# Attention kernel on 8 cores: the softmax denominator inverted by one reciprocal on VectorE in place of Ln and Exp on ScalarE, with empty slots added to the list of projection steps

## Chip, cores and metric

One Trainium2 chip, all 8 NeuronCores, one program on each. The batch of 16 sequences is split, 2 sequences a core, with no traffic between cores. The metric is the device time in microseconds (us) of the slowest core.

## What is computed

One transformer layer: attention over 2048 positions with 16 heads of width 64, a residual and a layer norm, then a matmul with int8 weights whose input is quantized row by row, and a second residual and layer norm.

```python
q = (einsum(x, Wq) / 1024**0.25); kk = (einsum(x, Wk) / 1024**0.25); v = einsum(x, Wv)
att = softmax(q @ kk.T, axis=-1)            # per head, 2048 x 2048
x = layernorm(x + (att @ v) @ Wu.T + bu)
x_scale = max(amax(|x|, axis=-1), 1e-6) / 127
x_q = round(x / x_scale)                    # int8 range
y = (x_q @ weight_q.T) * x_scale * weight_scale + bias
out = layernorm(x + y)
```

## The kernel before

The helper `Sched.emit` (L45) appends an instruction to its engine's list. Each engine then plays its own list in order, and the only links between engines are the waits given at `emit`. A wait at the head of an engine's list holds everything behind it on that engine. So the order in which the Python code emits is the order of the work.

For each of the core's two sequences (`seq`) the work is:

- **Projections.** Weights and x are loaded and cast, and q, k (each 64 groups of 8 matmuls) and v are made and kept in SBUF.
- **Attention loop.** Four groups of 512 query positions (`tg`), in each 8 pairs of heads (`j`, called a block below), in each 16 key chunks of 128 (`sc`, called a step below). A step issues two score matmuls for the two heads (L519, L524, they run side by side in the array) into one of two buffers `sc_ps`, one ScalarE exponential of 128x1024 (L528), and, two steps later through the list `pending`, four matmuls of `emit_attv`: two for the output (L453, L459, accumulated in `out_pair`) and two with a matrix of ones for the denominator (L464, L469, accumulated in `den_ps`). There are two `out_pair` buffers, taken by turns, and one `den_ps`.
- **End of a block.** `emit_epi_a` is emitted behind the last step's `emit_attv`, that is in step 1 of the next block, behind that step's exponential. It inverts the denominator: Ln from `den_ps` to `dtmp` (L476), then Exp with scale -1 to `rdp` (L480), both on ScalarE. The first denominator matmul of the next block (L464, `sc == 0`, emitted in step 2) waits on the Ln through `den_free`. `emit_epi_b` multiplies the outputs by `rdp` on VectorE (L490, L495); it is emitted in step 2.
- **Projection and feed-forward of finished rows.** `p3_micros` cuts the work on 128 finished positions (`tc`, 16 a sequence, 4 for each `tg`) into 14 pieces: m1, m1b, m2, m2b (4 matmuls each of the output projection, with evacuations on VectorE), m3 (first layer norm's statistics), m3b (Ln and Exp of one column on ScalarE L330 and L333, then normalization, maximum, scale on VectorE), m4 (quantization on VectorE), m5, m5b (4 transposes each, waiting for the quantized row; evacuation L373), m6, m6b, m7 (4 matmuls each), m7a (4 matmuls, then a VectorE chain that ends in `rin` L416), and m7b (Ln and Exp of one column, L421 and L424, normalization L427, store).

When a `tg` is done, its 4 x 14 pieces are put in `p3_queue`. One piece is taken at every odd step, but in block 0 only from step 3 on: 7 slots in block 0 and 8 in each of the other 7, so 63 slots in a `tg`. Whatever is left in the queue behind the fourth `tg`, and the pieces of the fourth `tg` itself, run after the attention loop with nothing beside them; that stretch is called the tail.

```python
if sc % 2 == 1 and (j > 0 or sc >= 3) and p3_queue:
    p3_queue.pop(0)()
if len(pending) >= 2:
    pending.pop(0)()
```

Of the kernel before, what the change touches and what calls it, by code (L numbers as in the profile page):

```python
# [7 lines left out]
F32 = mybir.dt.float32  # L8
# [3 lines left out]
AF = mybir.ActivationFunctionType  # L12
# [40 lines left out]
def build_program():  # L53
    nc = bass.Bass("TRN2", target_bir_lowering=False)
# [12 lines left out]
    out = nc.dram_tensor("out", [NSEQ, T, D], F32, kind="ExternalOutput").ap()  # L67

    with ExitStack() as ctx:
        E = ctx.enter_context  # L70
# [6 lines left out]
        k_sb = E(nc.sbuf_tensor("k_sb", [128, KC * T], BF16))  # L77
        v_aug = E(nc.sbuf_tensor("v_aug", [128, NSC * 1024], BF16))
        exp_sb = [E(nc.sbuf_tensor(f"exp{i}", [128, 1024], BF16)) for i in range(4)]
        dtmp = E(nc.sbuf_tensor("dtmp", [128, 512], F32))  # L80
        out_t = E(nc.sbuf_tensor("out_t", [128, D], F32))
        rdp = E(nc.sbuf_tensor("rdp", [128, 512], F32))
        ones128 = E(nc.sbuf_tensor("ones128", [128, 64], BF16))
# [20 lines left out]
        den_ps = E(nc.psum_tensor("den_ps", [128, 512], F32))  # L104
# [22 lines left out]
        S = Sched()  # L127
# [17 lines left out]
        den_free = [0]  # L145
        rdp_free = [0]
        dtmp_free = [0]
        bank7 = [0]
        last_store = [0]
        outn_rd = [0, 0]  # L150
# [44 lines left out]
        for seq in range(NSEQ):  # L195
# [49 lines left out]
            for tc in range(NTC):  # L245
                for og in range(2):
# [3 lines left out]
                    for kc in range(KC):  # L250
                        waits = []
                        if kc == 0:
                            waits = (list(wv_ready) + list(xf_ready[1]) +
                                     [("pool", setup_pool), ("dve", p1_free[slot])])
# [5 lines left out]
                                     waits=waits)  # L260
# [3 lines left out]
                                waits=[("pe", tpe)], nosync=True)  # L264
# [6 lines left out]
            def p3_micros(tg_, tc):  # L271
                par = tg_ % 2
# [147 lines left out]
                def m7b():  # L420
# [14 lines left out]
                        waits=[("dve", tno)], sem="st")  # L435
                    last_store[0] = ts

                return [m1, m1b, m2, m2b, m3, m3b, m4, m5, m5b, m6, m6b, m7,
                        m7a, m7b]

            outn_done = [0, 0]
            p3_queue = []
# [1 line left out]
            def emit_attv(j, sc, tg, buf, te_tick):  # L444
                hA, hB = 2 * j, 2 * j + 1
                par = j % 2
                op = out_pair[par]
                wA = [("act", te_tick)]
                if sc == 0:
                    wA.append(("dve", op_free[par]))  # L450
                S.emit("tensor", lambda te, vo=1024 * sc + 64 * hA, b=buf,
                       st_=(sc == 0), sp=(sc == NSC - 1):
                       te.matmul(op[0:64, :], v_aug[:, vo:vo + 64],  # L453
                                 exp_sb[b][:, 0:512], start=st_, stop=sp,
                                 tile_position=(0, 0), skip_group_check=True),
                       waits=wA)
                S.emit("tensor", lambda te, vo=1024 * sc + 64 * hB, b=buf,
                       st_=(sc == 0), sp=(sc == NSC - 1):
                       te.matmul(op[64:128, :], v_aug[:, vo:vo + 64],  # L459
                                 exp_sb[b][:, 512:1024], start=st_, stop=sp,  # L460
                                 tile_position=(0, 64), skip_group_check=True))
                wD = [("act", den_free[0])] if sc == 0 else []
                S.emit("tensor", lambda te, b=buf, st_=(sc == 0), sp=(sc == NSC - 1):
                       te.matmul(den_ps[0:64, :], ones128[:, 0:64],  # L464
                                 exp_sb[b][:, 0:512], start=st_, stop=sp,
                                 tile_position=(0, 0), skip_group_check=True),
                       waits=wD)
                tdn = S.emit("tensor", lambda te, b=buf, st_=(sc == 0), sp=(sc == NSC - 1):
                             te.matmul(den_ps[64:128, :], ones128[:, 0:64],  # L469
                                       exp_sb[b][:, 512:1024], start=st_, stop=sp,  # L470
                                       tile_position=(0, 64), skip_group_check=True))
                attv_tick[buf] = tdn
                return tdn

            def emit_epi_a(tdn):
                tln = S.emit("scalar", lambda s_: s_.activation(  # L476
                    out=dtmp[:], in_=den_ps[:], func=AF.Ln),
                    waits=[("pe", tdn), ("act", dtmp_free[0])], nosync=True)
                den_free[0] = tln
                tre = S.emit("scalar", lambda s_: s_.activation(  # L480
                    out=rdp[:], in_=dtmp[:], func=AF.Exp, scale=-1.0),
                    waits=[("dve", rdp_free[0])])
                dtmp_free[0] = tre
                return tre

            def emit_epi_b(j, tg, tre):
                hA, hB = 2 * j, 2 * j + 1
                par = tg % 2
                opp = out_pair[j % 2]
                ttA = S.emit("vector", lambda v, h=hA, p=par: v.tensor_tensor(  # L490
                    out=outn[p][(h % 2) * 64:(h % 2) * 64 + 64,
                                512 * (h // 2):512 * (h // 2) + 512],
                    in0=opp[0:64, :], in1=rdp[0:64, :], op=ALU.mult),
                    waits=[("pe", outn_rd[par]), ("act", tre)], nosync=True)
                ttB = S.emit("vector", lambda v, h=hB, p=par: v.tensor_tensor(  # L495
                    out=outn[p][(h % 2) * 64:(h % 2) * 64 + 64,
                                512 * (h // 2):512 * (h // 2) + 512],
                    in0=opp[64:128, :], in1=rdp[64:128, :], op=ALU.mult), nosync=True)
                op_free[j % 2] = ttB
                rdp_free[0] = ttB  # L500
                if j == 7:
                    outn_done[par] = ttB
# [4 lines left out]
            for tg in range(NTG):  # L507
                for j in range(8):
                    for sc in range(NSC):
# [4 lines left out]
                        if first_att[0]:  # L514
# [6 lines left out]
                               waits=wsc)  # L521
# [7 lines left out]
                            out=exp_sb[e][:], in_=sc_ps[b][:], func=AF.Exp),  # L529
                            waits=[("pe", t2m), ("pe", attv_tick[ebuf])], nosync=True)  # L530
# [8 lines left out]
                        def deferred(j_=j, sc_=sc, tg_=tg, e_=ebuf, tk=te_):  # L539
                            tdn = emit_attv(j_, sc_, tg_, e_, tk)  # L540
                            if sc_ == NSC - 1:
                                tre = emit_epi_a(tdn)
                                pending_b[0] = (lambda jj=j_, tt=tg_, tr=tre:
                                                emit_epi_b(jj, tt, tr))
                        pending.append(deferred)

                for i in range(4):
                    p3_queue.extend(p3_micros(tg, 4 * tg + i))
# [57 lines left out]
def _get_nc():  # L606
    if "nc" not in _NC_CACHE:
        _NC_CACHE["nc"] = build_program()
    return _NC_CACHE["nc"]
# [33 lines left out]
if __name__ == "__main__":  # L643
    print("building program...")
    nc = build_program()
    print("instructions:", nc.n_instructions())
```

How the kernel before makes its waits and increments, by code:

```python
            def replay(eng_name, eng):  # L559
                own = ENG_SEM[eng_name]
                last_wait = {}
                self_serial = eng_name in ("vector", "scalar", "gpsimd")
                k = 0
                for builder, waits, sname, inc, nosync in S.ops[eng_name]:
                    if self_serial and k > 0 and not nosync:
                        eng.wait_ge(sem[own], k)
                    k += inc
                    for w_sem, val in waits:
                        if w_sem == own:
                            continue
                        if last_wait.get(w_sem, -1) >= val:
                            continue
                        eng.wait_ge(sem[w_sem], val)
                        last_wait[w_sem] = val
                    builder(eng).then_inc(sem[sname], inc)
# [3 lines left out]
            @block.sync  # L579
            def _(se):
                replay("sync", se)
                se.wait_ge(sem["st"], total_st)
```

## Time and profile before

| | |
|---|---|
| median of the runs | 2176.43 us (2175.62 to 2177.24) |
| profiled execution, its time | 2176.97 us |
| its span, the slowest of the 8 cores | 2175.4 us (the fastest core: 2164.7) |
| PE (TensorE) busy | 1639.3 us, 75% |
| ACT (ScalarE) busy | 1062.9 us, 49% |
| DVE (VectorE) busy | 785.4 us, 36% |
| DMA, mean | 41 GB/s |

Busy time is a share of the whole span, and the stages differ: the attention loops keep PE and ACT busy, the projections PE, and the tails none of them. PE's busy time counts pipelined matmuls with modelled ends, so it is no measure of PE's peak. "PEclk" in a row is the granted clock of TensorE as a share of its full 2.4 GHz.

### The profile page before, as it was taken

Reading aid. Unit: us, or ns where it says so; the run is one execution under the profiler, and the core shown is the slowest. Engines: PE = TensorE matmul, PEld = TensorE weight load, DVE = VectorE, ACT = ScalarE, POOL = GpSimd, SP = SyncE. Lnnn points to the kernel's source line nnn. Section 1 sums busy time; section 2 is a strip of 40 time slices with the busy share of each in tenths; the row PEclk is TensorE's granted clock in tenths of the full one; section 3 lists DMA queues with packets and bytes.
Section 4 is the critical chain, followed back from the end, with each engine's and each line's share of the span. In section 5 each row is a group of like instructions: output and inputs, shape, how many; then the busy total and the mean of one; then the engine's idle time right before and its main releaser. Section 6 shows DMA issues by size and latency. Waiting matters only on the chain.

```text
span 2175.4 us, 24767 instructions; the slowest of 8 cores (2164.7 to 2175.4 us)
## 1 busy us (share of the span) xinstructions
PE 1639.3 (75%) x8960; PEld 528.5 (24%) x8960; DVE 785.4 (36%) x1168; ACT 1062.9 (49%) x1281; POOL 33.6 (2%) x37
## 2 busy tenths in 40 slices
PE   0678979988888888874406779798988988888643
PEld 0233412222222222221102334222222222222111
DVE  2233410144335334435522334102443444245354
ACT  0000079867777777750000000798777767777500
POOL 0300000000000000000002000000000000000000
PEclk9989989989999999986658999899999989999765
DMA  7521000000100001001065220000010000010010
GB/s 200 158 77 48 16 25 1 1 20 20 39 20 20 20 20 31 28 20 36 22 184 154 78 61 6 22 1 1 20 39 20 20 20 20 20 39 20 20 39 29
DMA packets 26037, 89.17 MB, mean 41 GB/s; under 512 B 3008, under 2 KB 5056, under 8 KB 25920
## 3 DMA queue, kind: packets, MB, share of 16 engines
q1 hardware_dynamic: 25920, 87.60, 13.2%
q8 instruction: 75, 1.23, 0.2%
q14 instruction: 42, 0.34, 0.1%
HBM read 70.81 MB, written 16.78 MB: 40 GB/s over the span
## 4 chain that ended last, share of the span: by engine, by line
PE 48%; ACT 17%; DVE 17%; DMA 9%; issue 7%; DVEq 1%; POOL 0%; SPq 0%; ACTq 0%; POOLq 0%
ACT exp L528 14%; PE sc_ps L219 10%; PE op L453 8%; PE sc_ps L519 8%; PE p_ps L383 7%; PE den_ps L464 5%; PE p_ps L283 5%; PE sc_ps L257 5%; DMA stage<-wq 2%; DVE amx L341 2%; DMA stage<-x_fm 2%; DMA stage<-wk 2%; ACT dtmp L476 1%; DVE wslot L172 1%; DMA stage<-wv 1%
## 5 line engine op out<-in xcount | busy, mean ns | idle before, releaser
L528 ACT ACTIVATE exp<-sc_ps 128x1024 bf16<-128x1024 f32 x1024 | 971.8, 1041 | 495.5 <-PE sc_ps L524 493.2
L519 PE MATMUL sc_ps<-q_sb,k_sb 64*128 64x512 bf16 x1024 | 405.5, 396 | 66.0 <-ACT exp L528 41.4
L464 PE MATMUL den_ps<-exp,ones 128*64 128x512 bf16 x1024 | 408.2, 399 | 40.8 <-ACT dtmp L476 40.8
L453 PE MATMUL op<-exp,v_aug 128*64 128x512 bf16 x1024 | 431.3, 421 | 0.6 <-ACT exp L528 0.6
L459 PE MATMUL op<-exp,v_aug 128*64 128x512 bf16 x1024 | 431.3, 421 | 0.0
L524 PE MATMUL sc_ps<-q_sb,k_sb 64*128 64x512 bf16 x1024 | 411.6, 402 | 0.0
L469 PE MATMUL den_ps<-exp,ones 128*64 128x512 bf16 x1024 | 409.7, 400 | 0.0
L219 PE MATMUL sc_ps<-arena,wslot 128*128 128x512 bf16 x1024 | 227.8, 386 | 176.5 <-POOL arena L189 150.9
L519 PEld LDWEIGHTS sc_ps<-q_sb,k_sb 64*128 64x128 bf16 x1024 | 95.1, 93 | 513.9 <-issue 513.9
L490 DVE TENSOR_TENSOR arena<-op,rdp 64x512 bf16<-64x512 f32 x64 | 43.7, 682 | 408.6 <-ACT rdp L480 408.6
L283 PE MATMUL p_ps<-wslot,arena 128*128 128x512 bf16 x512 | 146.6, 419 | 43.2 <-DVE arena L300 21.3
L453 PEld LDWEIGHTS op<-exp,v_aug 128*64 128x64 bf16 x1024 | 110.4, 108 | 279.2 <-issue 277.3
L219 PEld LDWEIGHTS sc_ps<-arena,wslot 128*128 128x128 bf16 x1024 | 101.4, 99 | 302.8 <-issue 186.4
L383 PE MATMUL p_ps<-wslot,arena 128*128 128x512 bf16 x512 | 152.7, 434 | 15.6 <-DVE arena L394 8.0
L528 ACT ACT_TABLE_LOAD x1 | 1.3, 1283 | 285.9 <-PE sc_ps L524 285.9
L363 PE MATMUL p_ps<-ident_sb,arena 128*128 128x128 bf16 x128 | 17.3, 282 | 159.2 <-DVE arena L352 159.2
L257 PE MATMUL sc_ps<-wslot,arena 128*128 128x512 bf16 x512 | 116.3, 391 | 25.4 <-DVE v_aug L263 25.4
L464 PEld LDWEIGHTS den_ps<-exp,ones 128*64 128x64 bf16 x1024 | 115.0, 112 | 57.2 <-issue 57.2
L469 PEld LDWEIGHTS den_ps<-exp,ones 128*64 128x64 bf16 x1024 | 115.0, 112 | 0.0
L459 PEld LDWEIGHTS op<-exp,v_aug 128*64 128x64 bf16 x1024 | 110.3, 108 | 0.0
L172 DVE CAST wslot<-stage 128x1024 bf16<-128x1024 f32 (+1 forms) x80 | 54.8, 692 | 137.9 <-DMA stage<-wq 43.3
L421 ACT ACTIVATE rln<-rin 128x1 f32<-128x1 f32 x32 | 6.5, 203 | 193.9 <-DVE rin L416 193.9
(46 smaller groups left out, 1099.6 us busy)
## 6 DMA issues: line engine op xcount, KB each, us to landing
stage<-x_fm SPq DMA_DIRECT2D x32, 512.0 KB, 4.6
xres<-x_tm SPq DMA_DIRECT2D x32, 512.0 KB, 4.4
out<-out_t SPq DMA_DIRECT2D x32, 512.0 KB, 2.9
stage<-wq SPq DMA_DIRECT2D x16, 512.0 KB, 4.7
stage<-wk SPq DMA_DIRECT2D x16, 512.0 KB, 4.5
stage<-wv SPq DMA_DIRECT2D x16, 512.0 KB, 4.1
stage<-wu SPq DMA_DIRECT2D x16, 512.0 KB, 4.6
stage<-w SPq DMA_DIRECT2D x16, 128.0 KB, 2.1
```

Source lines behind the costliest of these rows:

```text
L172: g.tensor_copy(out=wslot[sl][:, o:o + D], in_=s_),
L219: te.matmul(p, wslot[sl][:, wo:wo + 128], x_fmb[:, xo:xo + 512], start=st_, stop=sp),
L257: te.matmul(p, x_fmb[:, xo:xo + 128], wslot[0][:, wo:wo + 512], start=st_, stop=sp),
L283: te.matmul(p3_ps[:], outn[p][:, oo:oo + 128], wslot[1][:, wo:wo + 512], start=st_, stop=sp),
L383: te.matmul(p3_ps[:], xqT_v[:, xo:xo + 128], wslot[0][:, wo:wo + 512], start=st_, stop=sp),
L453: te.matmul(op[0:64, :], v_aug[:, vo:vo + 64], exp_sb[b][:, 0:512], start=st_, stop=sp, tile_position=(0, 0), skip_group_check=True),
L459: te.matmul(op[64:128, :], v_aug[:, vo:vo + 64], exp_sb[b][:, 512:1024], start=st_, stop=sp, tile_position=(0, 64), skip_group_check=True))
L464: te.matmul(den_ps[0:64, :], ones128[:, 0:64], exp_sb[b][:, 0:512], start=st_, stop=sp, tile_position=(0, 0), skip_group_check=True),
L469: te.matmul(den_ps[64:128, :], ones128[:, 0:64], exp_sb[b][:, 512:1024], start=st_, stop=sp, tile_position=(0, 64), skip_group_check=True))
L519: te.matmul(sc_ps[b][:, 0:512], k_sb[0:64, ko:ko + 128], q_sb[0:64, qo:qo + 512], start=True, stop=True),
L524: te.matmul(sc_ps[b][:, 512:1024], k_sb[64:128, ko:ko + 128], q_sb[64:128, qo:qo + 512], start=True, stop=True))
L528: te_ = S.emit("scalar", lambda s_, b=sbuf_i, e=ebuf: s_.activation(out=exp_sb[e][:], in_=sc_ps[b][:], func=AF.Exp), waits=[("pe", t2m), ( ...
```

## The change

Three edits. The Ln and Exp on ScalarE are replaced by one VectorE `reciprocal` that reads `den_ps` and writes `rdp`; `dtmp` goes. The denominator matmul that waited on the Ln now waits on the reciprocal. And the list that `p3_micros` returns gets four empty entries (`gap`), two ahead of m3b and two ahead of m7b: 18 entries for each `tc` where there were 14. An empty entry takes a slot and issues nothing.

```diff
-                return [m1, m1b, m2, m2b, m3, m3b, m4, m5, m5b, m6, m6b, m7,
-                        m7a, m7b]
+                gap = lambda: None
+                return [m1, m1b, m2, m2b, m3, gap, gap, m3b, m4, m5, m5b, m6,
+                        m6b, m7, m7a, gap, gap, m7b]
...
-                wD = [("act", den_free[0])] if sc == 0 else []
+                wD = [("dve", den_free[0])] if sc == 0 else []
...
             def emit_epi_a(tdn):
-                tln = S.emit("scalar", lambda s_: s_.activation(
-                    out=dtmp[:], in_=den_ps[:], func=AF.Ln),
-                    waits=[("pe", tdn), ("act", dtmp_free[0])], nosync=True)
-                den_free[0] = tln
-                tre = S.emit("scalar", lambda s_: s_.activation(
-                    out=rdp[:], in_=dtmp[:], func=AF.Exp, scale=-1.0),
-                    waits=[("dve", rdp_free[0])])
-                dtmp_free[0] = tre
+                tre = S.emit("vector", lambda v: v.reciprocal(
+                    out=rdp[:], in_=den_ps[:]),
+                    waits=[("pe", tdn)])
+                den_free[0] = tre
                 return tre
...
-                    waits=[("pe", outn_rd[par]), ("act", tre)], nosync=True)
+                    waits=[("pe", outn_rd[par])])
```

## Rows read from the trace of the kernel before

**Rows 1.** The page, part 4: the chain that ended last, shares by engine.
```profile
PE 48%; ACT 17%; DVE 17%; DMA 9%; issue 7%; DVEq 1%; POOL 0%; SPq 0%; ACTq 0%; POOLq 0%
```

**Rows 2.** Windows by stage: start:end length, busy by engine (instructions), PEclk, DMA share, GB/s.
```profile
286.00:417.00 131.00, 121.21 (x774) 34.73 (x772) 9.64 (x14) 128.55 (x146) 0.00 (x0) 0.97 0.00 1
417.00:965.00 548.00, 472.36 (x2778) 135.00 (x2776) 225.21 (x336) 400.08 (x481) 0.00 (x0) 0.93 0.07 24
965.00:1095.00 130.00, 54.19 (x160) 18.24 (x160) 65.06 (x98) 3.33 (x17) 0.00 (x0) 0.62 0.10 33
```

**Rows 3.** Groups by line and shape: busy, mean ns of one, idle before by releaser.
```profile
L476 ACT ACTIVATE dtmp<-den_ps 128x512 f32<-128x512 f32 x64 | 41.0, 641 | 32.9 <-PE den_ps L469 32.9
L480 ACT ACTIVATE rdp<-dtmp 128x512 f32<-128x512 f32 x64 | 40.3, 630 | 7.5 <-ACT dtmp L476 0.8
...
L346 DVE RECIPROCAL rxs<-xsv 128x1 f32<-128x1 f32 x32 | 5.2, 163 | 3.3
...
L343 DVE TENSOR_SCALAR xsv<-amx 128x1 f32<-128x1 f32 x32 | 4.9, 153 | 3.4
```

**Rows 4.** The same view: a VectorE operation that reads 128x512 from PSUM.
```profile
L263 DVE CAST v_aug<-sc_ps 128x512 bf16<-128x512 f32 x64 | 43.7, 690 | 61.8 <-PE sc_ps L257 61.8
```

**Rows 5.** Timeline from 304 on, ends of blocks: start, us, instruction, idle before.
```profile
304.48 0.38 PE L469 MATMUL den_ps<-exp,ones 128*64 128x512 bf16 x1
...
306.24 0.38 PE L464 MATMUL den_ps<-exp,ones 128*64 128x512 bf16 x1 [0.68 <-ACT dtmp L476]
...
306.58 0.39 PE L519 MATMUL sc_ps<-q_sb,k_sb 64*128 64x512 bf16 x1
...
306.72 14.88 ACT L528 ACTIVATE exp<-sc_ps 128x1024 bf16<-128x1024 f32 x16
...
338.69 14.74 ACT L528 ACTIVATE exp<-sc_ps 128x1024 bf16<-128x1024 f32 x16
```

**Rows 6.** Timeline of ACT, pairs of steps with a matmul piece, then a transpose piece.
```profile
426.08 1.94 ACT L528 ACTIVATE exp<-sc_ps 128x1024 bf16<-128x1024 f32 x2 [0.78 <-PE sc_ps L524]
...
483.75 1.02 ACT L528 ACTIVATE exp<-sc_ps 128x1024 bf16<-128x1024 f32 x1 [3.95 <-PE sc_ps L524]
485.28 1.02 ACT L528 ACTIVATE exp<-sc_ps 128x1024 bf16<-128x1024 f32 x1 [0.51 <-PE sc_ps L524]
```

**Rows 7.** Windows around two waits of PE for the quantized row.
```profile
438.00:441.10 3.10, 0.04 (x2) 0.00 (x0) 2.56 (x6) 1.33 (x2) 0.00 (x0) 0.82 0.00 0
441.10:446.70 5.60, 5.56 (x26) 1.66 (x26) 3.19 (x4) 3.05 (x4) 0.00 (x0) 0.50 0.01 3
446.70:460.00 13.30, 13.30 (x84) 3.77 (x82) 3.46 (x5) 9.69 (x10) 0.00 (x0) 1.00 0.00 0
478.50:481.50 3.00, 0.00 (x1) 0.03 (x1) 2.48 (x6) 1.30 (x2) 0.00 (x0) 0.91 0.00 0
481.50:489.00 7.50, 7.50 (x36) 2.12 (x36) 1.88 (x2) 3.56 (x4) 0.00 (x0) 0.58 0.01 2
```

**Rows 8.** Waits, whole span, and the same view of 417:965 (second row).
```profile
PE den_ps L464 <- ACT dtmp L476: 40.8, 56, 2.8
...
ACT rln L421 <- DVE rin L416: 19.7, 12, 2.5
```

**Rows 9.** Timeline of DVE in the first tail and where it begins.
```profile
965.90 0.69 DVE L495 TENSOR_TENSOR arena<-op,rdp 64x512 bf16<-64x512 f32 x1
...
986.26 0.69 DVE L373 COPY arena<-p_ps 128x1024 bf16<-128x1024 bf16 x1
...
1000.37 0.81 DVE L427 TENSOR_SCALAR out_t<-arena,mv,rstd 128x1024 f32<-128x1024 f32 x1 [0.77 <-ACT rstd L424]
...
1089.91 0.81 DVE L427 TENSOR_SCALAR out_t<-arena,mv,rstd 128x1024 f32<-128x1024 f32 x1 [0.77 <-ACT rstd L424]
```

**Rows 10.** Timeline of ACT at the first tail's start.
```profile
963.71 0.60 ACT L476 ACTIVATE dtmp<-den_ps 128x512 f32<-128x512 f32 x1 [0.87 <-PE den_ps L469]
```

More of the change, by code:

```diff
@@ L79, in build_program @@
         exp_sb = [E(nc.sbuf_tensor(f"exp{i}", [128, 1024], BF16)) for i in range(4)]
-        dtmp = E(nc.sbuf_tensor("dtmp", [128, 512], F32))
         out_t = E(nc.sbuf_tensor("out_t", [128, D], F32))
```

## The prediction

> **What bounds the kernel now.** I read the page's chain first, to see that no one engine carries the end [rows 1]: PE has 48% of it, ACT and DVE 17% each. So the stages must be read one by one, in the windows by stage [rows 2]. The reader is to see three kinds of stretch there.
>
> - The first `tg` of a sequence has no projection pieces. It takes 131 us for 128 steps and ACT is busy 128.55 of it. ACT bounds it: 16 exponentials take 14.88 us [rows 5], 0.93 us each.
> - The other three `tg`s take 548 us together and ACT is busy only 400.1 of it. The timeline of ACT says why [rows 6]: each pair of exponentials (1.94 us) is followed by 0.78 us of waiting for PE's scores, because a piece of four matmuls stands between them. There PE bounds, at 1.94 + 0.78 = 2.72 us a pair of steps.
> - In the tail (130 us) PE is busy 54.19, DVE 65.06 and ACT 3.33 us: one serial chain, each engine waiting for the other.
>
> Two more things matter. In 417:965 ACT waits 19.7 us in 12 places for `rin`, 1.64 us for each `tc` [rows 8]; that is m7b emitted too soon behind m7a's chain. And PE's clock follows its own pauses [rows 7]: PE stands still from 438.0 to 441.1 (0.04 us busy), and in the next 5.6 us the granted clock is 0.50, the lower level of 1.2 GHz, then 1.00 (2.4 GHz) again. After a second pause of 3.0 us the mean of the next 7.5 us is 0.58. At the lower level the exponentials start 1.53 us apart, not 0.93 (485.28 - 483.75, [rows 6]).
>
> **Part 1: the reciprocal's own time.** It removes from ACT 641 + 630 ns in each of 64 blocks [rows 3], 81 us of busy time. It adds to DVE 64 reciprocals of 128x512, of which the trace shows none. Bounds: an ordinary DVE operation on the same PSUM shape takes 690 ns [rows 4]; that is the low end, 0.7 us. The same instruction exists on one column: 163 ns, where its neighbour, a tensor_scalar of the same shape, takes 153 ns [rows 3]. If the 10 ns more is paid for every element, 512 of them add 5.1 us to 0.7, and the high end is 5.8 us. The same instruction is the nearer row, but some of the 10 ns may be paid once only, so I take about two thirds of the extra, R = 4.0 us, and keep both ends.
>
> This stands beside it and carries nothing above. The Trainium skill, "VectorE: DVE Perf Modes", section "First, the fixed hardware budget", says that the reciprocal runs as an iterated divide with a repeat count of 8. 
>
> **Part 2: what waits for it, where ACT bounds.** Take the end of block 0 [rows 5]. The last denominator matmuls start at 304.48 and end near 304.9. DVE is idle, so the reciprocal would run from 305.0 to 309.0. The next block's first denominator matmul now waits for it; behind it in PE's queue stand the scores of step 3, then everything else. It starts at 309.05, the scores 0.34 later (306.58 - 306.24), end 0.39 later, and the exponential of step 3 starts at about 309.85. Before, ACT ran its own Ln and Exp and started step 2's exponential at 306.72, step 3's 0.93 later, at 307.65. Cost: R - 1.8 = 2.2 us a block. The saved 1.27 us of ACT is in this already; it is swallowed by the stall, because only two score buffers exist and ACT runs dry.
>
> PE meanwhile stands still from 305.56 (where its wait for the Ln began, 306.24 - 0.68) to 309.05, 3.5 us, longer than the pauses of 3.0 and 3.1 us after which the clock fell [rows 7]. The low stretch there lasts about 4 to 6 us, some 2.5 steps of 1.53 us, each 0.6 us longer than 0.93: I add 1.4 us. Together 3.6 us. Such blocks: in each sequence 7 ends within the first `tg` and the one that falls into step 1 of the second, 8, so 16 x 3.6 = **+58 us**.
>
> **Part 3: the same where PE bounds.** There all of PE's standstill is lost, 309.05 - 305.56 = 3.5 us (R - 0.5). What Ln and Exp cost before goes off: PE waited 40.8 us in 56 places for the Ln [rows 8], 0.7 us each, plus some of ACT's 1.27 us; I take 1.0. Clock: 2.5 steps, each 0.6 us longer, and a matmul piece takes 0.9 us more in about four of ten cases: 1.9 us. Together 3.5 - 1.0 + 1.9 = 4.4 us for the other 23 ends a sequence inside the loop: 46 x 4.4 = **+202 us**.
>
> What is queued ahead of the reciprocal on DVE comes on top. The piece taken in step 1 is emitted just before it. Slots advance by 8 in a list of 18, so over a sequence step 1 meets (delays estimated from DVE's durations of these pieces, most of them 0.69 to 1.23 us an operation) m3b twice (its VectorE part, from ACT's Ln on, delays the reciprocal by some 3.8 us), m2b twice (1.2), m7a (3.4), m3 (1.0), and once m4 in the last slot of a `tg` (1.5): 15.9 us. Against it, a stalled PE later has less to wait for at m5, some 8.5 us. Net 7.4 a sequence, **+15 us**.
>
> **Part 4: the empty slots.** They do what they say within the loop: m7b comes six steps behind m7a, not two, and the 1.64 us of ACT go, for the 10 `tc`s whose m7b is still in the loop: -16.4 us a sequence. m3b has nothing to gain: in 417:965 there is no such wait before L330.
>
> But the slots don't suffice. A `tg` has 63; before, it needed 56; now it needs 4 x 18 = 72. Nine entries are left over at each of three `tg`s, 27 in all, one and a half `tc`, and they run in the tail. In the loop this frees time: the three `tg`s cost 548 us [rows 2]; without pieces a block takes (338.69 - 306.72) / 2 = 15.98 us [rows 5], 24 of them 384, so 164 / 12 = 13.7 us a `tc`, 20.5 us for 1.5. Both savings: 36.9 x 2 = **-74 us**.
>
> **Part 5: the tail.** One `tc` takes there (1089.91 - 1000.37) / 3 = 29.85 us [rows 9]. Before: from the last denominator (963.7, [rows 10]) to the end of the last normalization, 1090.7, 127.0 us. After: reciprocal 4.1, the two multiplications 1.4 (L495 is 0.69 us, L490 its twin), then the rest of the half done `tc` from L373 to its L427, 986.26 to 1001.18, 14.9, then five whole `tc`s, 149.25: 169.7 us. That is 42.7 more, twice: **+85 us**.
>
> **Sum:** 58 + 202 + 15 - 74 + 85 = +286 on the profiled execution's span of 2175.4; its own time, 2176.97, is within 0.6 us of the median of the runs, 2176.43. So 2176.4 + 286, rounded to 2460 us.
>
> **The rivals.**
>
> *Short reciprocal, faster.* If the one-column extra is paid once, R = 0.7. Then the wait before L464 is shorter than the Ln's, ACT gains about 1.0 us a block (-62 us), nothing is added by the clock, the tail costs 2 x 39.4 = 79, DVE delays 5, the slots still give -74: -52, 2124 us. For it: every other DVE row of this shape is 690 ns. Against it: the 10 ns between two equal neighbours. It decides where R is under about 1.8 us.
>
> *Same stalls, no clock loss.* If PE's pauses don't bring the clock down, 16 x 1.4 + 46 x 1.9 = 110 us go: 2350. For it: PE is interrupted in an otherwise dense stretch. Against: both pauses shown are shorter and were followed by 0.50 and 0.58.
>
> *Long reciprocal.* At R = 5.8, 1.8 us more in each of 64: +115, 2575 us.
>
> *The tail doesn't grow.* If the left-over pieces overlapped there, the change in tail falls to about 0, and 2375 results. Against: in the tail only one set of `arena` tiles and one `p3_ps` exist, and the `tc`s run one behind the other [rows 9].
>
> **How the numbers follow.** Forecast with R between 3.2 and 4.8 and the clock falling: 0.6. No clock loss: 0.15. Long reciprocal: 0.09. Short reciprocal: 0.09. No tail growth: 0.03; the rest, 0.04, is a mixture within 2%. The range takes in no clock loss and reaches close to the long end: 2350 to 2560. The forecast's own range is 2405 to 2520. A measurement of this kernel can tell about 2% (44 us) from no change. Slower by over 2%: 0.88; within 2%: 0.03; faster by over 2%: 0.09.
>
> **What the profile would show.** A RECIPROCAL of 128x512 x64 at about 4.0 us, DVE's busy time up by 256 us; L464 waiting for DVE, 62 times about 3.5 us; granted clock near 0.5 for some us behind each; first `tg` longer than 131 us by 25 to 30; the wait L421 <- L416 gone in the loop; tails of about 173 us, with L427 six times in each. A reciprocal of 0.7 us, or a clock that stays at 1.00 behind the waits, would make the prediction wrong.

## The result: 12% slower

| | |
|---|---|
| kernel before, median | 2177.3 us |
| changed kernel, median | 2441.5 us |
| ratio | 1.120 (95% interval 1.118 to 1.121) |
| span of the profiled execution | 2431.7 us (before 2175.4) |

Some executions have the cores of one die at a lower granted clock and take 1.5% or more longer; the medians are over all executions, the ratios over those without, in which the changed kernel's median is 2437 us.

The forecast was 2460 us, range 2350 to 2560, its own range 2405 to 2520. The time lies in both.

The page of the changed kernel, part 4 and two groups of part 5 (busy us, mean ns, then idle before and its releaser):

```profile
PE 58%; DVE 23%; DMA 9%; ACT 4%; issue 4%; DVEq 1%; POOL 0%; SPq 0%; ACTq 0%; POOLq 0%
...
L464 PE MATMUL den_ps<-exp,ones 128*64 128x512 bf16 x1024 | 434.6, 424 | 237.3 <-DVE rdp L476 237.3
...
L476 DVE RECIPROCAL rdp<-den_ps 128x512 f32<-128x512 f32 x64 | 214.9, 3358 | 279.0 <-PE den_ps L469 273.0
```

ACT's share of the chain fell from 17% [rows 1] to 4%, DVE's rose from 17% to 23%. The reciprocal takes 3.36 us. PE waits 237.3 us for it at L464; the Ln there had cost it 40.8 us [rows 8].

The timeline of the changed kernel at the end of block 0, to be held against [rows 5]:

```profile
304.90 0.38 PE L469 MATMUL den_ps<-exp,ones 128*64 128x512 bf16 x1
...
305.42 3.36 DVE L476 RECIPROCAL rdp<-den_ps 128x512 f32<-128x512 f32 x1 [19.82 <-PE den_ps L469]
305.58 0.40 PE L453 MATMUL op<-exp,v_aug 128*64 128x512 bf16 x1
...
308.93 0.38 PE L464 MATMUL den_ps<-exp,ones 128*64 128x512 bf16 x1 [2.94 <-DVE rdp L476]
...
309.78 1.94 ACT L524 ACTIVATE exp<-sc_ps 128x1024 bf16<-128x1024 f32 x2 [2.84 <-PE sc_ps L520]
```

DVE is free and starts as soon as the denominator is there. PE can issue two more output matmuls and then stands for 2.94 us, and ACT runs dry for 2.84 us behind it. The windows behind that wait (length, busy times, then PEclk, DMA share, GB/s):

```profile
308.90:310.20 1.30, 1.27 (x10) 0.43 (x10) 1.27 (x2) 0.42 (x1) 0.00 (x0) 1.00 0.00 0
310.20:313.60 3.40, 3.40 (x18) 0.68 (x18) 0.09 (x1) 2.54 (x3) 0.00 (x0) 0.54 0.00 0
313.60:325.00 11.40, 11.24 (x75) 3.15 (x74) 0.46 (x1) 11.16 (x13) 0.00 (x0) 0.99 0.01 2
```

The clock stays at 1.00 for 1.3 us behind the wait, is then at 0.54 for 3.4 us, and comes back. This is the step of the forecast that stood on two pauses of 3.0 and 3.1 us of another kind [rows 7].

The windows of its three kinds of stretch, first sequence, to be held against [rows 2]:

```profile
286.00:446.00 160.00, 134.04 (x780) 34.90 (x776) 37.00 (x23) 125.08 (x132) 0.00 (x0) 0.87 0.00 1
446.00:1047.00 601.00, 484.28 (x2706) 131.33 (x2704) 276.21 (x320) 374.11 (x423) 0.00 (x0) 0.88 0.05 18
1047.00:1225.00 178.00, 72.24 (x229) 24.79 (x228) 94.49 (x139) 4.63 (x23) 0.00 (x0) 0.66 0.11 37
```

The mean clock of the first stretch is 0.87 where it was 0.97, and no engine is busy all through any of them: in the second ACT has 374.11 of 601 us, PE 484.28, DVE 276.21.

**The whole by stages.** All the comparisons below use this table. Its times are read off the timelines of DVE, first sequence of the profiled core: from the first to the eighth block's multiplication by `rdp` (7 blocks without pieces); from the eighth to the thirty-second (24 blocks, the three later `tg`s); from the thirty-second to the end of the last normalization.

| kernel | 7 blocks, no pieces | 24 blocks with pieces | tail |
|---|---|---|---|
| before | 111.6 | 546.7 | 125.5 |
| changed | 136.6 | 610.0 | 165.0 |
| gaps_only | 111.6 | 501.5 | 167.8 |
| recip_only | 136.5 | 640.6 | 128.1 |
| fill | 123.5 | 588.4 | 165.2 |
| recip_ahead | 136.5 | 579.4 | 164.8 |
| recip_64 | 103.9 | 519.6 | 169.5 |
| copy_first | 104.8 | 625.1 | 127.0 |
| copy_split | 104.1 | 580.0 | 126.8 |
| recip_g57 | 136.2 | 643.0 | 127.7 |
| copy_split_g57 | 104.1 | 577.3 | 129.9 |
| gap_m5 | 111.5 | 501.0 | 127.0 |
| gap_m5_m7b | 111.7 | 480.5 | 126.8 |
| gap2_m5_m7b | 111.6 | 472.7 | 130.5 |

For the change: 25.0 + 63.3 + 39.5 = 127.8 us a sequence, 255.6 for two, against 256.3 between the two spans.

### The profile page after: what moved, and what is told of

Read it like the earlier page. It is cut to its first block, busy times and chain, and to the rows that moved or that the text cites. A ratio compares the mean times of both kernels' runs of the same rounds, so it can differ in the third digit from the quotient of the medians.

```text
span 2431.7 us, 24703 instructions; the slowest of 8 cores (2422.4 to 2431.7 us)
## 1 busy us (share of the span) xinstructions
PE 1724.9 (71%) x8960; PEld 535.0 (22%) x8960; DVE 1001.1 (41%) x1232; ACT 1005.9 (41%) x1153; POOL 33.6 (1%) x37
## 4 chain that ended last, share of the span: by engine, by line
PE 58%; DVE 23%; DMA 9%; ACT 4%; issue 4%; DVEq 1%; POOL 0%; SPq 0%; ACTq 0%; POOLq 0%
PE sc_ps L515 12%; PE op L453 12%; PE den_ps L464 9%; PE sc_ps L218 9%; DVE rdp L476 9%; PE p_ps L382 7%; PE p_ps L282 4%; PE sc_ps L256 4%; ACT exp L524 3%; DMA stage<-wq 2%; DVE amx L340 2%; DMA stage<-x_fm 2%; DMA stage<-wk 1%; DVE wslot L171 1%; DMA stage<-wv 1%
## 5 line engine op out<-in xcount | busy, mean ns | idle before, releaser
L524 ACT ACTIVATE exp<-sc_ps 128x1024 bf16<-128x1024 f32 x1024 | 986.4, 1037 | 795.9 <-PE sc_ps L520 736.2
L464 PE MATMUL den_ps<-exp,ones 128*64 128x512 bf16 x1024 | 434.6, 424 | 237.3 <-DVE rdp L476 237.3
L515 PE MATMUL sc_ps<-q_sb,k_sb 64*128 64x512 bf16 x1024 | 431.7, 422 | 30.4 <-DVE wslot L171 22.3
L453 PE MATMUL op<-exp,v_aug 128*64 128x512 bf16 x1024 | 452.2, 442 | 1.3 <-ACT exp L524 1.3
L459 PE MATMUL op<-exp,v_aug 128*64 128x512 bf16 x1024 | 452.6, 442 | 0.0
L469 PE MATMUL den_ps<-exp,ones 128*64 128x512 bf16 x1024 | 436.6, 426 | 0.0
L520 PE MATMUL sc_ps<-q_sb,k_sb 64*128 64x512 bf16 x1024 | 435.7, 426 | 0.0
L476 DVE RECIPROCAL rdp<-den_ps 128x512 f32<-128x512 f32 x64 | 214.9, 3358 | 279.0 <-PE den_ps L469 273.0
L382 PE MATMUL p_ps<-wslot,arena 128*128 128x512 bf16 x512 | 170.5, 477 | 34.3 <-DVE arena L372 22.2
L282 PE MATMUL p_ps<-wslot,arena 128*128 128x512 bf16 x512 | 150.6, 430 | 46.2 <-DVE arena L299 34.6
L453 PEld LDWEIGHTS op<-exp,v_aug 128*64 128x64 bf16 x1024 | 112.3, 110 | 304.0 <-issue 301.7
L464 PEld LDWEIGHTS den_ps<-exp,ones 128*64 128x64 bf16 x1024 | 120.0, 117 | 253.9 <-issue 253.9
L469 PEld LDWEIGHTS den_ps<-exp,ones 128*64 128x64 bf16 x1024 | 120.3, 117 | 0.0
L420 ACT ACTIVATE rln<-rin 128x1 f32<-128x1 f32 x32 | 6.9, 214 | 238.5 <-DVE rin L415 238.5
```

Source lines behind the costliest of these rows:

```text
L282: te.matmul(p3_ps[:], outn[p][:, oo:oo + 128], wslot[1][:, wo:wo + 512], start=st_, stop=sp),
L382: te.matmul(p3_ps[:], xqT_v[:, xo:xo + 128], wslot[0][:, wo:wo + 512], start=st_, stop=sp),
L453: te.matmul(op[0:64, :], v_aug[:, vo:vo + 64], exp_sb[b][:, 0:512], start=st_, stop=sp, tile_position=(0, 0), skip_group_check=True),
L459: te.matmul(op[64:128, :], v_aug[:, vo:vo + 64], exp_sb[b][:, 512:1024], start=st_, stop=sp, tile_position=(0, 64), skip_group_check=True))
L464: te.matmul(den_ps[0:64, :], ones128[:, 0:64], exp_sb[b][:, 0:512], start=st_, stop=sp, tile_position=(0, 0), skip_group_check=True),
L469: te.matmul(den_ps[64:128, :], ones128[:, 0:64], exp_sb[b][:, 512:1024], start=st_, stop=sp, tile_position=(0, 64), skip_group_check=True))
```

## Experiments

Each is timed beside the kernel before on the same chip; ratios are to that one. Where a text below says how many us one kernel lies over or under another, it is taken from the ratios (0.01 is 21.8 us). The waits in the fences are, in this order: us in total, times, longest.

### The two halves of the change

**gaps_only**

```diff
 # the kernel before
-                return [m1, m1b, m2, m2b, m3, m3b, m4, m5, m5b, m6, m6b, m7,
-                        m7a, m7b]
+                return [m1, m1b, m2, m2b, m3, gap, gap, m3b, m4, m5, m5b, m6,
+                        m6b, m7, m7a, gap, gap, m7b]
```

> The kernel before with the four empty entries alone; Ln and Exp stay on ScalarE. My theory (what the slots save in the loop, 74 us, is given back in the tails by the 27 left-over entries a sequence, 79 us): about 2182 us, with the tails longer by some 40 us each, six L427-type normalizations in each, and no wait of ACT for rin of the second norm in the loop. Rival (the slots are a gain, only the reciprocal costs): 2140 us or less.

Measured: 2172.7 us, ratio 0.996 (0.994 to 0.997). The loop gives 45 us a sequence (546.7 to 501.5), the tail takes 42 back (125.5 to 167.8). So the slots alone are nearly a draw, as expected: 9 us faster where I had counted a loss of 5; the rival's 2140 didn't come.

**recip_only**

```diff
 # the changed kernel
-                return [m1, m1b, m2, m2b, m3, gap, gap, m3b, m4, m5, m5b, m6,
-                        m6b, m7, m7a, gap, gap, m7b]
+                return [m1, m1b, m2, m2b, m3, m3b, m4, m5, m5b, m6, m6b, m7,
+                        m7a, m7b]
```

> The changed kernel without the empty entries: the reciprocal and its wait alone. My theory: nearly the whole of the loss, 2420 to 2440 us, tails as before plus 2 to 3 us each. Rival (the empty entries and the longer tails carry a third of the loss or more): under 2360 us.

Measured: 2420.1 us, ratio 1.111 (1.109 to 1.113), as expected. The reciprocal carries the loss. With it in place the empty entries cost 19 us instead of giving 9: in the loop they are worth 31 us a sequence (640.6 to 610.0) where they were worth 45, and the tail costs 37 more.

### What the wait costs, and through what

**fill**: work for PE while it would stand still.

```diff
 # the changed kernel, in emit_attv, ahead of the first denominator matmul
+                if sc == 0 and den_free[0]:
+                    nb = astep[0] % 2
+                    for r in range(NFILL):
+                        S.emit("tensor", lambda te, n=nb: te.matmul(
+                            sc_ps[n][:, 0:512], k_sb[0:64, 0:128],
+                            q_sb[0:64, 0:512], start=True, stop=True),
+                            waits=[("act", exp_tick[nb])] if r == 0 else [])
...
```

NFILL is 11. The second matmul of each pair, left out here, does the same for the other half of the buffer.

> The changed kernel with 11 pairs of score matmuls that nobody reads, placed where PE would stand still waiting for the reciprocal; they write the score buffer that is free then. The wait itself isn't shortened. My theory (the lower clock behind each wait costs some 1.5 to 2 us a block): 62 x 1.5 to 2.0 = 93 to 124 us faster than the changed kernel, 2320 to 2350 us, and granted clock 1.00 behind the waits of 2.9 us. Rival (the clock costs nothing, only the stall does): 2441 us or more.

Measured: 2365.8 us, ratio 1.086 (1.084 to 1.087), 74 us under the changed kernel though nothing was shortened. Windows over three such places show the clock:

```profile
300.00:320.00 20.00, 19.49 (x136) 6.06 (x134) 4.74 (x3) 17.12 (x20) 0.00 (x0) 1.00 0.01 1
320.00:345.00 25.00, 24.22 (x172) 7.85 (x170) 9.47 (x6) 19.33 (x22) 0.00 (x0) 1.00 0.00 1
```

Where ACT bounds, it gives (136.6 - 123.5) / 7 = 1.9 us a block. In the stretch with pieces it gives 21.6 us for 24 blocks, 0.9 each. So the clock is shown to cost at least about 74 us; the gain is less than the 93 I expected as the least. The filling lasts some 2.4 us, so standstills of 5 to 7 us stay partly open (60 waits at L475, its denominator matmul, still sum to 74.7 us, the longest 4.3), and what the clock costs behind those isn't in the 74.

**recip_ahead**: nothing new ahead of the reciprocal in DVE's queue.

```diff
 # the changed kernel
+                        if sc == 1 and len(pending) >= 2:
+                            pending.pop(0)()
                         if sc % 2 == 1 and (j > 0 or sc >= 3) and p3_queue:
                             p3_queue.pop(0)()
-                        if len(pending) >= 2:
+                        if sc != 1 and len(pending) >= 2:
                             pending.pop(0)()
```

> The changed kernel with one swap: in step 1 of a block the last denominator matmuls and the reciprocal are emitted ahead of that step's projection piece, so that nothing new stands before the reciprocal on VectorE. Amount of work unchanged. In the changed kernel the 62 waits of L464 sum to 237 us, 55 us over 62 times the shortest one of 2.94. Theory Q (that excess is lost time): the waits fall to near 182 us and the kernel is 40 to 55 us faster, about 2390 us. Rival (the displaced piece is late instead, and PE waits for it): within 15 us of 2441.

Measured: 2395.5 us, ratio 1.098 (1.091 to 1.105), 47 us under the changed kernel. The waits of L464, first in the changed kernel, then here:

```profile
PE den_ps L464 <- DVE rdp L476: 237.3, 62, 7.0
```

```profile
PE den_ps L464 <- DVE rdp L476: 178.6, 62, 6.6
```

They fall by 59 us. In the table the stretch with pieces is 31 us a sequence shorter. The run's interval is the widest of all: two executions took 2381 us, the profiled one 2410. In that one the slowest core, 6, ran its projections at a mean granted clock of 0.81 to 0.73 between 100 and 300 us and ended its first block at 340.3. Core 0 of the same execution had 0.96 to 0.86 there, ended its first block at 303.5, and has the same 579.3 us with pieces. So the late start belongs to that execution and not to the swap, and the gain is rather the 56 us by which 2381 lies under the changed kernel's 2437 than 47. The swap moves one emission, that of a step's output and denominator matmuls with the reciprocal. It changes PE's order too, but the gain is about as large as the fall of the waits, which speaks for what is queued ahead of the reciprocal as the lost time. The changed kernel's timeline of DVE shows the worst case, a block whose step 1 takes m3b; PE waits 6.86 us there:

```profile
466.67 0.81 DVE L335 TENSOR_SCALAR arena<-arena,mv,rstd 128x1024 f32<-128x1024 f32 x1 [4.56 <-ACT rstd L332]
467.58 1.22 DVE L340 TENSOR_REDUCE amx<-arena 128x1 f32<-128x1024 f32 x1
...
469.50 3.36 DVE L476 RECIPROCAL rdp<-den_ps 128x512 f32<-128x512 f32 x1 [0.17 <-DVE rxs L345]
```

**recip_64**: a short reciprocal.

```diff
 # the changed kernel
+        S.emit("vector", lambda v: v.memset(rdp[:], 1.0))
...
-                    out=rdp[:], in_=den_ps[:]),
+                    out=rdp[:, 0:64], in_=den_ps[:, 0:64]),
```

> The changed kernel with the reciprocal over 64 of the 512 columns only (the rest of rdp holds ones from a memset, so the normalization is left out for them); waits, order and empty entries unchanged. It gives the reciprocal's price per column and what the change would do if the reciprocal were short. My theory: duration linear in columns, 163 ns + 63 x 6.25 ns = 0.56 us; PE's wait gone; 2120 us as in my rival with the short reciprocal, less 8 us since the empty entries gave 4 us where I had counted a loss of 5: about 2110 us. Rival (the added VectorE instruction and its wait cost by themselves): over 2177 us.

Measured: 2204.0 us, ratio 1.010 (1.008 to 1.012): under 2%, but clear of no change. The duration is as expected:

```profile
L477 DVE RECIPROCAL rdp<-den_ps 128x64 f32<-128x64 f32 x64 | 35.7, 558 | 253.8 <-PE den_ps L470 248.0 <-PE sc_ps L521 1.9 <-DVE rin L416 1.0
```

The total isn't: I had 2110. Without pieces the short reciprocal gives what I had counted, (111.6 - 103.9) / 7 = 1.1 us a block. With pieces it is 18 us a sequence slower than Ln and Exp with the same list (519.6 against 501.5 of gaps_only). Its waits, both sequences:

```profile
PE den_ps L465 <- DVE rdp L477: 62.0, 41, 4.4
```

A wait of 4.4 us for an instruction of 0.56 us is a wait for the queue ahead of it. In gaps_only the Ln is waited for 32.0 us in 62 places, at most 1.1 us. The granted clock shows the difference too: over the stretch with pieces its mean is 0.92 here (415:935) and 0.96 there (421:921).

### PE's wait, or DVE's time?

**copy_first**: PE waits for a copy only.

```diff
 # recip_only
-                tre = S.emit("vector", lambda v: v.reciprocal(
-                    out=rdp[:], in_=den_ps[:]),
-                    waits=[("pe", tdn)])
-                den_free[0] = tre
+                den_free[0] = S.emit("vector", lambda v: v.tensor_copy(
+                    out=dcp[:], in_=den_ps[:]),
+                    waits=[("pe", tdn)])
+                tre = S.emit("vector", lambda v: v.reciprocal(
+                    out=rdp[:], in_=dcp[:]))
```

> As recip_only (no empty entries), but VectorE first copies den_ps to SBUF (0.7 us), the denominator matmul waits for that copy, and the reciprocal works from the copy. VectorE's work grows by 64 x 0.7 us more. My theory (the loss is PE standing still behind the wait, with the clock that follows): the loss vanishes, 2130 to 2180 us, and L464's waits shrink from 2.9 us or more to under 1 us. Rival (the loss is VectorE's added 215 us, which delays the projection pieces): 2400 us or more.

Measured: 2328.1 us, ratio 1.067 (1.065 to 1.070). Neither side. Without pieces my theory holds fully: 104.8 us, less than the 111.6 of before, with a reciprocal of 3.35 us in every block. With pieces only 15 of the 94 us come back (640.6 to 625.1; before 546.7). Waits of PE in the loop of recip_only (285:1060), then waits in the stretch 285:1020 here:

```profile
PE den_ps L463 <- DVE rdp L475: 112.6, 30, 6.9
```

```profile
PE den_ps L464 <- DVE dcp L476: 37.0, 28, 4.2
...
ACT rln L421 <- DVE rin L416: 27.2, 12, 4.6
ACT rln L330 <- DVE rin L325: 10.5, 4, 3.4
PE p_ps L283 <- DVE arena L492: 12.7, 3, 4.2
```

The wait at L464 shrank by 76 us but isn't gone (up to 4.2 us: the copy too stands behind pieces on DVE), and others took its place. ACT's Ln of one column waits 27.2 us for `rin` at m7b (13.7 in recip_only) and 10.5 at m3b, and PE's matmuls and transposes of the pieces (L283, L363, L383) wait 35 us more than in recip_only. All of these wait for DVE, which has 3.4 us of reciprocal between their pieces. PE's waits for ACT's exponential grew as well, from 11.1 to 32.6 us, and the mean granted clock with pieces is 0.89 (0.86 in recip_only, 0.93 before).

**copy_split**: the same, the reciprocal in four parts.

```diff
 # copy_first, in the step loop (emit_rec: the reciprocal over columns c0 to c1)
-                        if sc == 2 and pending_b[0] is not None:
-                            pending_b[0]()
-                            pending_b[0] = None
+                        if pending_b[0] is not None:
+                            if j == 0 and sc == 2:
+                                emit_rec(0, 512)
+                                pending_b[0]()
+                                pending_b[0] = None
+                            elif j > 0 and sc in (2, 4, 6, 8):
+                                emit_rec(64 * sc - 128, 64 * sc)
+                            elif j > 0 and sc == 10:
+                                pending_b[0]()
+                                pending_b[0] = None
```

> copy_first (2328 us) with its reciprocal cut into four of 128 columns, emitted at steps 2, 4, 6 and 8 between the projection pieces, and the multiplications at step 10 (in block 0 and in the tail uncut, as before). VectorE's total time grows a little. Theory L (what is left of the loss in copy_first is a piece's VectorE work standing behind 3.4 us in one lump): the three later groups fall from 625 us by at least half of their 79 us, total under 2250 us. Theory D (it is VectorE's total time that PE and ScalarE wait for): within 20 us of 2328.

Measured: 2243.2 us, ratio 1.029 (1.027 to 1.030). The stretch with pieces falls by 45 of its 79 us (625.1 to 580.0) while DVE's reciprocal time grows from 3.36 to 4 x 0.95 us a block. So the lump is the larger part, and DVE's total isn't the limit. The edit also moves the multiplications from step 2 to step 10; what that is worth alone was not tried. 33 us a sequence over the kernel before remain. They are not taken apart here, but the copy, which still stands behind pieces, keeps PE waiting (285:970; before, in 285:965, the Ln had cost 20.3 us):

```profile
PE den_ps L464 <- DVE dcp L476: 33.7, 27, 4.2
```

### Better slots

**gap_m5**

```diff
 # the kernel before
-                return [m1, m1b, m2, m2b, m3, m3b, m4, m5, m5b, m6, m6b, m7,
-                        m7a, m7b]
+                return [m1, m1b, m2, m2b, m3, m3b, m4, gap, m5, m5b, m6, m6b,
+                        m7, m7a, m7b]
```

> The kernel before (Ln and Exp on ScalarE) with one empty entry, between m4 and m5: 15 entries, 60 of 63 slots, nothing left over. My theory (PE waits 3.05 us for the quantized row at every m5 in the loop and its clock falls after it; an entry gives VectorE two more steps): 24 x (1.9 + 1.4) = 80 us faster, about 2097 us, tails unchanged. Rival (the wait only moves to the next piece): within 20 us of 2177.

Measured: 2088.3 us, ratio 0.958 (0.956 to 0.959), 9 us under the 2097 expected. One empty entry at the place where PE waits, ahead of m5, gives 46 us a sequence with no tail to pay.

**gap_m5_m7b**: a `gap` ahead of m7b as well.

> As gap_m5 with a second empty entry before m7b: 16 entries, 64 for 63 slots, so 3 entries a sequence (m7a, empty, m7b) are left for the tail. My theory: 24 x 1.6 = 39 us off gap_m5 for ScalarE's wait for rin, 12 us back in the tails: 2070 us. Rival (ScalarE's wait is hidden behind PE there): gap_m5's time or more.

Measured: 2049.0 us, ratio 0.940 (0.939 to 0.942). 21 us a sequence more, as expected in the loop. The tail did not grow (126.8), though I had set 6 us a sequence for the three left-over entries.

**recip_g57**: recip_only with the 16-entry list of gap_m5_m7b.

> The reciprocal and its wait with the better list of slots (one empty entry before m5, one before m7b, 16 entries). The same list took 128 us off the kernel with Ln and Exp. If the losses add up independently: 2420 - 128 = about 2290 us. If the reciprocal's standstills already gave VectorE the time that the empty entries give, they take off less: 2310 to 2350 us.

Measured: 2424.5 us, ratio 1.114 (1.112 to 1.115): the list that takes some 130 us off with Ln and Exp takes nothing off with the reciprocal, less than either expectation. The waits say why:

```profile
PE den_ps L464 <- DVE rdp L476: 341.4, 62, 8.4
```

104 us more than in the changed kernel. A list of 16 entries against 8 slots a block comes back to the same pieces in every second block. In the timeline the waits run 6.6, 5.0, 6.6, 5.1, 6.6, 5.1 in the first such `tg`, then 8.4 and 5.1 by turns, and about 6.9 in the third. With 18 or 14 entries the step 1 of a block meets cheap pieces too.

**copy_split_g57**: copy_split with that list.

> copy_split (2243 us) with the same 16-entry list. It asks whether any placement lets the VectorE reciprocal beat ScalarE's Ln and Exp, which take 2049 us with this list. Adding up: 2243 - 128 = 2115 us. If VectorE's time is no limit once nothing waits in its queue, ScalarE's 81 us saved show and it gets under 2049 us; if VectorE is the limit in the three later groups, 2100 us or more.

Measured: 2246.4 us, ratio 1.031 (1.029 to 1.034): nothing gained over copy_split, and on the side (2100 or more) that I had put down to DVE's total. The run doesn't show that total to be the cause: my condition, that nothing waits in DVE's queue, isn't met, since the copy meets the same fixed pieces. No placement tried here lets the reciprocal beat Ln and Exp:

```profile
PE den_ps L465 <- DVE dcp L477: 175.7, 62, 6.0
```

**gap2_m5_m7b**

```diff
 # gap_m5_m7b
-                return [m1, m1b, m2, m2b, m3, m3b, m4, gap, m5, m5b, m6, m6b,
-                        m7, m7a, gap, m7b]
+                return [m1, m1b, m2, m2b, m3, m3b, m4, gap, gap,
+                        lambda: (m5(), m5b()), m6, m6b, m7, m7a, gap, m7b]
```

> Ln and Exp on ScalarE; m5 and m5b in one piece, two empty entries before it and one before m7b, again 16 entries. With one entry PE still waits 0.95 us at each m5 in the loop (22.7 us in 24). Theory: that goes too, 20 to 25 us off 2049, about 2025 us. Rival: the merged piece of eight transposes holds the scores back and ScalarE runs dry for as long: 2049 us.

Measured: 2038.0 us, ratio 0.936 (0.934 to 0.938), the fastest here: 6.4% under the kernel before and 16.4% under the changed one. It gives about 11 us of the 20 to 25 expected: in the loop 8 us a sequence, and the tail takes some of it back (126.8 to 130.5). PE's waits at m5 are down to those of the tails, 8 of them, so the theory's first half holds. The 22.7 us of the expectation are those of gap_m5; in gap_m5_m7b, which it was counted from, only 7.1 us a sequence were left in the loop, so 14 us were there to gain.

## Why the prediction was right, step by step

**Part 1, the reciprocal's price: between the ends, a sixth under the value taken.** 3.36 us, not 4.0. The traces now have four sizes: 164 ns on one column, 558 on 64, 953 on 128 (from SBUF) and 3358 on 512. From 64 to 512 it is 2.80 us for 448 columns, 6.25 ns each. The one-column row had shown 10 ns over its neighbour. About half of that is per element (5.2 ns beyond the (690 - 153) / 511 = 1.05 of ordinary operations, [rows 3, 4]), where I had taken two thirds; the rest is paid once. The Trainium skill's repeat count of 8 ("VectorE: DVE Perf Modes", "First, the fixed hardware budget") had given an estimate of 4.4 us. The measurement decides: 6.25 ns is 6 cycles of the 0.96 GHz stated on that page.

**Part 2, ends where ACT bounds: right in total, with two errors that cancel, which is luck.** Forecast 3.6 us a block, measured 25.0 / 7 = 3.6. By its own formula R - 1.8 is 1.6, not 2.2. The clock then takes 2.0, not 1.4; fill gives back 1.9 of it. The low stretch begins up to 1.3 us behind the wait and lasts 2 to 4 steps. The forecast took the clock's fall from a standstill of 3.5 us, longer than the two shown; the measured 2.94 us is shorter than both, so those rows would not have carried the step. That the clock fell all the same was not argued for.

**Part 3, ends where PE bounds: the size is right and the reason too simple.** The three parts of the forecast for this stretch were, in a sequence, 3.6 (one more end of the first kind), 101 (23 ends) and 7 (the queue on DVE), 112 together; recip_only shows 94 (546.7 to 640.6), and R alone is worth 24 x 0.64 = 15 of the difference. But I had put it all down to the wait at L464. Copy_first takes about two thirds of that wait away (112.6 to 37.0 us) and only 15 us return with pieces, so for most of it there is a second cause behind the first: DVE's queue. A reciprocal of 3.4 us in one piece makes every later step that needs DVE late by the same amount. While PE stood still for it, this didn't show. Copy_split, which cuts the piece in four, gets 45 of the remaining 79 us back; how the rest divides is open.

The delay by pieces queued ahead was taken as 15.9 us a sequence, with 8.5 returned at m5. The changed kernel's waits exceed 62 x 2.94 = 182 us by 55, 27 a sequence, and recip_ahead returns 23 (by the ratios) to 31 (in the table) a sequence. This term was under-sized: 7.4 against 23 or more. The return at m5 was right: PE waits there 18.4 us in the changed kernel's loop (446:1047) and 26.8 in recip_ahead's (core 0, 440:1010). What was too small is the delay. M3b is as forecast, 3.9 us twice, but m4 takes 3.7 (counted 1.5), m3 2.1 (1.0) and m2b 1.7 twice (1.2). And I had counted only the piece of step 1: where that entry is empty, m7a's chain from step 15 of the block before can still be running, which costs 2.1 us twice (a wait of 5.07 where 2.94 is the plain one):

```profile
498.79 0.60 PE L464 MATMUL den_ps<-exp,ones 128*64 128x512 bf16 x1 [5.07 <-DVE rdp L476]
```

**Part 4, the slots: right alone, not with the reciprocal.** Forecast -37 us a sequence in the loop; gaps_only shows -45, for a reason not taken apart, the change itself -31 (recip_only to changed). The sum had reciprocal and slots independent of each other. That -37 lies between the two is in part luck. The wait of m7b did go: in the changed kernel L420, which is L421 of before, waits 238.5 us in 12 places, all in the tails. The forecast used the wait at m5 [rows 7] as evidence for the clock, and the change places no empty entry there; gap_m5 shows that one is worth 46 us a sequence.

**Part 5, the tail: right.** +42.7 forecast, +39.5 measured in the table, which leaves out the reciprocal ahead of its first row. The left-over pieces run there serially, six normalizations in each tail, one about every 30 us, like the four of before in [rows 9].

**The rivals.** "Short reciprocal, faster" was wrong as a mechanism, which its condition never tested: recip_64 has R = 0.56 and is 1% slower, not 2124 us. What failed is the sentence that the wait before L464 would be shorter than the Ln's, and with it that the clock would add nothing. It compared durations and gave DVE's queue 5 us in all, where the waits are 62.0 us against 32.0 for the Ln. "No clock loss" is excluded by fill and by the windows; the 2350 of that rival is 90 us away. "The tail doesn't grow" is excluded by the table. "Long reciprocal" is excluded by the 3.36 us.

**What the profile should have shown.** RECIPROCAL x64: yes. DVE's busy time up by 256 us: 215.7 (1001.1 - 785.4), by R. L464 62 times about 3.5 us: 62 times, 3.8 on average, between 2.74 and 7.0. The first `tg` 25 to 30 us longer: 25.0 over its 7 blocks.

## What to carry to other kernels

An operation moved from one engine to another changes its place in a queue as well as its duration: list what is emitted just ahead of it on the new engine, and what behind it waits for that engine, before comparing nanoseconds. Where an instruction blocks a double-buffered loop, price the standstill and then the clock behind it. Empty slots pay where a trace names the wait that they cover and while the list still fits the slots there are; count both, and look at which pieces meet the same place again and again.

## What was not expected of the hardware

- The fp32 reciprocal on VectorE costs 6.25 ns a column (558 ns at 64, 3358 ns at 512), six times the 1.05 ns of ordinary operations, (690 - 153) / 511 from [rows 3, 4].
- In these traces the granted clock doesn't fall at the end of a wait of 2.94 us but up to 1.3 us later, when PE is already busy again: PEclk 1.00, then 0.54. All 7 such waits of the first `tg` were followed by matmuls at the lower level (0.63 us where 0.40 is usual for L453), for 2 to 4 steps.
